# The second graph product sums the nodes in another order, and VectorE transposes A's blocks

### Which function is being tuned?

```python
def adjacent_mat(adj):
    adj = adj + jnp.eye(adj.shape[0])
    deg = jnp.sum(adj, axis=1)
    dinv = jnp.where(deg > 0, deg ** (-0.5), 0.0)
    return dinv[:, None] * adj * dinv[None, :]

h = relu(layernorm(x))
x = x + A @ (adjacent_mat((A + A.T) * 0.5) @ h)      # first and second graph product
h = relu(layernorm(x))
q, k, v = h @ W_q.T + b_q, h @ W_k.T + b_k, h @ W_v.T + b_v
z = (q @ k.T) / sqrt(512) * A
z = where(z == 0, -10000, z)
x = x + relu(softmax(z, axis=1) @ v)
```

### What does the change do?

Position k of strip m now stands for a node that is not m * 128 + k. A's 128 rows are landed by four transfers, each into 32 partitions, in runs of 2 KB: partition 32b + i gets the columns b * 512 to b * 512 + 511 of the rows i, 32 + i, 64 + i and 96 + i. VectorE's transpose of 32x32 blocks then gives, for each k-tile, 128 partitions that are the nodes b * 512 + 32m + k, with b from 0 to 3. TensorE's transposes of A are gone. The first product reads its strips of S with the same order of the nodes (runs of 32 columns, 512 apart), U is written to and read from such runs, and the column of half dinv is brought into that order through a scratch in DRAM. The weights' tiles and small rows in the same memory move to places that the order leaves free, and the products with them read and write in two levels.

```diff
+    def strip(tile, m):
+
+        return tile.rearrange("p t (b x) -> p t b x", b=4)[:, :, :, bass.ds(32 * m, 32)]
+
+    def blocks(tile):
+        return tile.rearrange("p t (b k) -> p t b k", b=4)
...
-    A_row = at("A_row", [P, 2, N], f32, REG_G)
+    A_blk = at("A_blk", [P, 2, N], f32, REG_G)
+    A_T = [at(f"A_T{b}", [P, QT, P], f32, REG_G + 60 * KB + 2 * KB * b) for b in range(2)]
...
+            with nc.allow_non_contiguous_dma(reason="2048 values, one a partition and tile"):
+                sp.wait_ge(hdinv_ready, 1)
+                sp.dma_start(dinv_dram.rearrange("(t p) -> p t", p=P), half_nodes[:, :]).then_inc(dinv_stored, 16)
+                sp.wait_ge(dinv_stored, 16)
+                for b in range(4):
+                    sp.dma_start(half_dinv[32 * b:32 * b + 32, :],
+                                 dinv_dram[b * D:(b + 1) * D].rearrange("(m k) -> k m", k=32)).then_inc(dinv_in, 16)
...
             def rows_in(m, j):
-                sp.dma_start(A_row[:, j, :], adj[ds(m * P, P), :]).then_inc(arow_in[j], 16)
+                for b in range(4):
+                    sp.dma_start(A_blk[32 * b:32 * b + 32, j, :].rearrange("i (g k) -> i g k", g=4),
+                                 adj[ds(m * P, P), b * D:(b + 1) * D].rearrange("(g i) k -> i g k", g=4))\
+                        .then_inc(arow_in[j], 16)
+
+            def x_load(m, j):
                 sp.dma_start(x_in[:, j, :], x[ds(m * P, P), :]).then_inc(xt_in[j], 16)
...
                 for j in range(2):
                     m = 2 * i + j
-                    sp.wait_ge(x1_ready, m + 1)
-                    sp.wait_ge(blocks_T, NQ * m + NQ)
+                    sp.wait_ge(at_ready, NQ * m + NQ)
                     rows_in(m + 2, j)
                     x1_store(m, j)
+                    x_load(m + 2, j)
...
                 for q in range(NQ):
-                    if q < NQ - 1:
-                        transposes(q + 1, j)
-                    elif not isinstance(m, int) or m < NT - 1:
-
-                        pe.wait_ge(arow_in[1 - j], arrived(m, j))
-                        transposes(0, 1 - j)
                     if q == 2 and (not isinstance(m, int) or m >= 1):
                         transpose_h(m - 1, 1 - j)
                     pe.wait_ge(lo_ready, NQ * m + RING2 + q + 1)
                     for k in range(QT):
                         t = QT * q + k
-                        u = U[:, :, t * P:(t + 1) * P]
-                        last = three(Y[j][:, :].rearrange("p (c n) -> p c n", c=QT), ring_hi[q % 2][:, k, :], ring_lo[q % 2][:, k, :],
+                        u = strip(U[:, :, :], t)
+                        last = three(Y[j][:, :].rearrange("p (c b k) -> p c b k", c=QT, b=4), ring_hi[q % 2][:, k, :], ring_lo[q % 2][:, k, :],
                                      u[:, 0:QT, :], u[:, QT:2 * QT, :], t == 0, t == NT - 1)
                     last.then_inc(ring_used, 1)
...
             def s_hi(m, q):
 
                 act.wait_ge(ring_used, NQ * m + q - 1)
-                nc.scalar.activation(ring_hi[q % 2][:, :, :], S[:, QT * q:QT * q + QT, ds(m * P, P)],
+                nc.scalar.activation(blocks(ring_hi[q % 2][:, :, :]), strip(S[:, QT * q:QT * q + QT, :], m),
                                      ACT.Copy).then_inc(hi_ready, 1)
...
+            def a_hi(m, q):
+
+                act.wait_ge(at_ready, NQ * m + q + 1)
+                act.wait_ge(ring_used, NQ * m + RING2 + q - 1)
+                nc.scalar.activation(ring_hi[q % 2][:, :, :], A_T[q % 2][:, :, :], ACT.Copy).then_inc(hi_ready, 1)
...
-                nc.scalar.activation(U[:, 0:QT, ds(m * P, P)], Y[j][:, :].rearrange("p (c n) -> p c n", c=QT), ACT.Copy,
-                                     scale=half_dinv[:, ds(m, 1)]).then_inc(u_hi_ready, 1)
-
-            act.wait_ge(hdinv_ready, 1)
+                nc.scalar.activation(strip(U[:, 0:QT, :], m), Y[j][:, :].rearrange("p (c b k) -> p c b k", c=QT, b=4),
+                                     ACT.Copy, scale=half_dinv[:, ds(m, 1)]).then_inc(u_hi_ready, 1)
...
+            act.wait_ge(dinv_in, 64)
             u_hi(0, 0)
...
+            def a_blocks(m, q, j):
+
+                n = NQ * m + q
+                if q == 0:
+                    dve.wait_ge(arow_in[j], 64 * (m // 2 + 1) if isinstance(m, int) else 32 * (m - j) + 64)
+                if not isinstance(m, int) or n >= 2:
+                    dve.wait_ge(hi_ready, n + RING2 - 1)
+                    dve.wait_ge(lo_ready, n + RING2 - 1)
+                nc.vector.transpose(A_T[q % 2][:, :, :].rearrange("p c (g i) -> p c g i", g=4),
+                                    A_blk[:, j, :].rearrange("p (g c k) -> p c g k", g=4, c=NT)[:, QT * q:QT * q + QT])\
+                    .then_inc(at_ready, 1)
+
+            def a_lo(m, q):
+
+                dve.wait_ge(hi_ready, NQ * m + RING2 + q + 1)
+                nc.vector.tensor_tensor(ring_lo[q % 2][:, :, :], A_T[q % 2][:, :, :], ring_hi[q % 2][:, :, :].bitcast(f32),
+                                        ALU.subtract).then_inc(lo_ready, 1)
...
+                if t == 4:
+                    nc.vector.scalar_tensor_tensor(half_nodes[:, :], dpow[:, :], 0.5, deg_pos[:, :], ALU.mult, ALU.mult)\
+                        .then_inc(hdinv_ready, 1)
                 if t in STAGE_AT:
                     s_lo_01(2 + STAGE_AT.index(t))
-            nc.vector.scalar_tensor_tensor(half_dinv[:, :], dpow[:, :], 0.5, deg_pos[:, :], ALU.mult, ALU.mult)\
-                .then_inc(hdinv_ready, 1)
...
             def phase2(m, j):
                 later = not isinstance(m, int) or m >= 1
-                t_lo(m, RING2, 1)
+                more = not isinstance(m, int) or m < NT - 1
+                a_blocks(m, 2, j)
+                a_lo(m, 1)
                 if later:
                     stats1(m - 1, 1 - j)
-                t_lo(m, RING2, 2)
+                a_blocks(m, 3, j)
+                a_lo(m, 2)
                 if later:
                     norm1(m - 1, 1 - j)
-                t_lo(m, RING2, 3)
+                if more:
+                    a_blocks(m + 1, 0, 1 - j)
+                a_lo(m, 3)
                 if later:
                     h_lo(m - 1, 1 - j)
-                if not isinstance(m, int) or m < NT - 1:
-                    t_lo(m + 1, RING2, 0)
+                if more:
+                    a_blocks(m + 1, 1, 1 - j)
+                    a_lo(m + 1, 0)
```

More of the change, by code:

```diff
@@ L39, in build @@
     x1_dram = nc.dram_tensor("x1_scratch", [N, D], f32).ap()
+    dinv_dram = nc.dram_tensor("dinv_scratch", [N], f32).ap()
     BASE = (nc.sbuf_base + 31) // 32 * 32
@@ L91, in build @@
     for name, n in (("neg_half", NT), ("deg", NT), ("deg_pos", NT), ("deg_min", NT), ("dpow", NT),
-                    ("half_dinv", NT), ("rstd0", NT), ("pos_rstd", NT), ("g_scale", NT), ("cbias", NT), ("bq_col", DT), ("bk_col", DT),
+                    ("half_nodes", NT), ("half_dinv", NT), ("rstd0", NT), ("pos_rstd", NT), ("g_scale", NT), ("cbias", NT), ("bq_col", DT), ("bk_col", DT),
                     ("qbias", DT), ("c0", 1), ("bqk", 1), ("bqk4", DT), ("bn", 12), ("mv", 4), ("vareps", 2), ("rstd", 2),
@@ L98, in build @@
     neg_half, deg, deg_pos, deg_min, dpow = (cols[k] for k in ("neg_half", "deg", "deg_pos", "deg_min", "dpow"))
+    half_nodes = cols["half_nodes"]
     half_dinv, pos_rstd, g_scale = (cols[k] for k in ("half_dinv", "pos_rstd", "g_scale"))
@@ L106, in build, with runs, halves, col @@
     W_r = at("W_r", [P, NT // 2, N], f32r, REG_S + 64 * KB)
+    def runs(row):
+        return row.rearrange("p (b x) -> p b x", b=4)
+    def halves(row, n):
+        return runs(row)[:, 2 * n:2 * n + 2, 0:2 * P].rearrange("p u (v k) -> p u v k", v=2)
+    def col(tile, a):
+        return tile[:, a // 2, a % 2, :]
+    def row4(tile):
+        return tile.rearrange("p (u v k) -> p u v k", u=2, v=2)
     def w_place(tensor, n, t):
-        return tensor[:, 2 * n + t // 2, (t % 2) * D:(t % 2 + 1) * D]
+        return halves(tensor[:, 2 * n + t // 2, :], t % 2)
     def w_tile(n, t):
@@ L118, in w_hi @@
     def w_hi(n, t):
-        return W_r[:, DT * n + t, 2 * D:3 * D]
+        return runs(W_r[:, DT * n + t, :])[:, :, 2 * P:3 * P].rearrange("p (u v) k -> p u v k", u=2)
     def bias_sum(n):
-        return W[:, 6, n * D:(n + 1) * D]
+        return halves(W[:, 6, :], n)
     def bias_lo(n):
-        return W_r[:, 6, n * D:(n + 1) * D]
+        return halves(W_r[:, 6, :], n)
     def bias_hi(n):
-        return W_r[:, 7, n * D:(n + 1) * D]
-    ones_r = W_r[:, 0, 3 * D:3 * D + P]
-    ones = W[:, 1, 3 * D:3 * D + P]
+        return halves(W_r[:, 7, :], n)
+    ones_r = W_r[:, 0, 3 * P:4 * P]
+    ones = W[:, 1, 3 * P:4 * P]
     ctx = ExitStack()
@@ L145, in build @@
         bias_in = sem("bias_in")
+        dinv_stored, dinv_in = sem("dinv_stored"), sem("dinv_in")
         w_in = sem("w_in")
@@ L165, in build @@
         hi_ready, lo_ready, ring_used = sem("hi_ready"), sem("lo_ready"), sem("ring_used")
```

(81 more changed lines are left out.)

### Where does the old version spend its time?

The page is one execution under the profiler, slowest core; times in us unless marked ns, Lnnn a source line. Parts: engine busy times, 40 slices in busy tenths (PEclk is TensorE's granted clock), DMA queues, the critical chain, the costliest instruction groups (busy, mean ns, idle before and its releaser), DMA issues.

```text
span 939.2 us, 12061 instructions
## 1 busy us (share of the span) xinstructions
PE 908.8 (97%) x4406; PEld 757.9 (81%) x4406; DVE 439.2 (47%) x921; ACT 244.8 (26%) x543; POOL 17.3 (2%) x28
## 2 busy tenths in 40 slices
PE   2879999999999999999999999999999999999997
PEld 2778888888888888888888888888888888888886
DVE  6685333345534444444454544444443444444442
ACT  0684222243222122222122122122222222222222
POOL 0110000000000000000000000000000000000000
PEclk9999999999999999999999999999999999999999
DMA  9930003000313233332110211112120111112200
GB/s 356 422 129 1 1 0 134 0 0 0 112 68 132 90 114 134 134 112 93 75 35 1 89 68 68 45 68 68 68 68 23 67 67 67 45 67 68 68 23 23
DMA packets 21106, 75.17 MB, mean 80 GB/s; under 512 B 3024, under 2 KB 3024, under 8 KB 14928
## 3 DMA queue, kind: packets, MB, share of 16 engines
q1 hardware_dynamic: 21072, 74.72, 22.1%
HBM read 66.33 MB, written 8.39 MB: 80 GB/s over the span
## 4 chain that ended last, share of the span: by engine, by line
PE 94%; DMA 3%; SPq 2%; ACT 1%; DVE 0%; issue 0%; DVEq 0%; ACTq 0%
PE bank L217 28%; PE bank L219 28%; PE bank L218 28%; PE bank L385 3%; PE bank L478 3%; DMA S<-in_adj 3%; SPq L227 2%; PE bank L308 1%; PE bank L319 1%; PE bank L397 1%; ACT S L568 0%; SPq L229 0%; PE bank L327 0%; PE bank L328 0%; DVE G_lo L811 0%
## 5 line engine op out<-in xcount | busy, mean ns | idle before, releaser
L559 ACT ACTIVATE ring_hi<-bank 128x512 fp32r<-128x512 f32 x128 | 74.9, 598 | 394.6 <-PE bank L385 160.3
L737 DVE TENSOR_TENSOR ring_lo<-bank,ring_hi 128x512 fp32r<-128x512 f32 x128 | 86.9, 689 | 180.6 <-ACT ring_hi L559 180.6
L217 PE MATMUL bank<-U,ring_hi 128*128 128x512 f32 x256 | 105.6, 412 | 0.0
L217 PE MATMUL bank<-G_hi,ring_hi 128*128 128x512 f32 x256 | 100.3, 392 | 4.8 <-DVE G_lo L811 4.8
L217 PE MATMUL bank<-V,ring_hi 128*128 128x512 f32 x256 | 102.8, 402 | 0.0
L217 PE MATMUL bank<-HT,q_T 128*128 128x512 f32 x256 | 101.0, 395 | 0.0
L219 PE MATMUL bank<-U,ring_lo 128*128 128x512 f32 x256 | 100.6, 393 | 0.0
L218 PE MATMUL bank<-G_lo,ring_hi 128*128 128x512 f32 x256 | 100.3, 392 | 0.0
L219 PE MATMUL bank<-G_hi,ring_lo 128*128 128x512 f32 x256 | 100.2, 391 | 0.0
L219 PE MATMUL bank<-V,ring_lo 128*128 128x512 f32 x256 | 100.1, 391 | 0.0
L218 PE MATMUL bank<-U,ring_hi 128*128 128x512 f32 x256 | 100.1, 391 | 0.0
(11 more groups left out here) (127 smaller groups left out, 1321.1 us busy)
## 6 DMA issues: line engine op xcount, KB each, us to landing
S<-in_adj SPq DMA_DIRECT2D x16, 1024.0 KB, 20.9
A_row<-in_adj SPq DMA_DIRECT2D x16, 1024.0 KB, 5.3
adj_row<-in_adj SPq DMA_DIRECT2D x15, 1024.0 KB, 4.8
H<-in_x SPq DMA_DIRECT2D x4, 1024.0 KB, 13.8
x_in<-in_x SPq DMA_DIRECT2D x16, 256.0 KB, 5.5
x_scratch<-x_out SPq DMA_DIRECT2D x16, 256.0 KB, 5.6
x_in<-x_scratch SPq DMA_DIRECT2D x16, 256.0 KB, 2.7
x<-x_out SPq DMA_DIRECT2D x16, 256.0 KB, 2.0
```

Source lines behind the costliest of these rows:

```text
L217: nc.tensor.matmul(pe_out, hi_l, hi_r, start=first, stop=False)
L559: nc.scalar.activation(ring_hi[q % 2][:, :, :], TB[q % 2][:, :].rearrange("p (k n) -> p k n", k=QT), ACT.Copy).then_inc(hi_ready, 1)
L737: nc.vector.tensor_tensor(ring_lo[q % 2][:, :, :], TB[q % 2][:, :].rearrange("p (k n) -> p k n", k=QT), ring_hi[q % 2][:, :, :].bitcast(f3 ...
```

### What were the times without the change?

| what | us |
|---|---|
| time, median of 3 | 941.5 (941.18 to 941.55) |
| span of the profiled execution | 939.2 |
| TensorE (PE) busy | 908.8 (97%) |
| VectorE (DVE) busy | 439.2 (47%) |
| ScalarE (ACT) busy | 244.8 (26%) |
| share of L385 (A's transposes) in the chain that ended last | 3.0% |
| A's rows in the second product, 1 MB: issue to landing | 5.3 |
| x's rows there, 256 KB: issue to landing | 5.5 |

### What did the forecast say?

TensorE was taken to bound the kernel in the second graph product: 941.5 less 29.4 for its transposes is 912.1, with 0.4 for small waits 912.5 us. The range was 909.5 to 921, with a chance of 0.88 for faster.

### Faster or slower?

Run time went down by 2.4%.

The change makes the kernel faster: 919.19 us (918.05 to 919.51) beside 941.34 us (941.14 to 941.55) for the kernel before, a ratio of 0.976 with a 95% interval from 0.9746 to 0.9774. That is 22.2 us less; 29 were forecast, and the time lies inside the forecast range.

A forecast was written before the change was run, and what follows sets the result against it.

The forecast's parts named there:

- What bounds the kernel: Second graph product, 275 to 475 us: TensorE is busy in all 200.00 us, VectorE 94.25 us, so TensorE's queue sets the end.
- What leaves: Second product: four A transposes ahead of every twelve matmuls, 0.46 us each time, 64 times, 29.4 us saved on TensorE.
- What was taken to cost nothing and did not: Second product's matmuls: same number and columns, moving operand read in runs of 32 elements, taken to cost nothing.
- What VectorE takes on: Four 128x512 block transposes a row tile, 0.7 us each; VectorE then works 9.0 us a tile, which fits.
- slack of under a microsecond: VectorE in each row tile, behind the layer-norm statistics: under a microsecond to spare, so some tiles may wait.
- The length of a row tile: Second product: a row tile takes 13.2 us before the change and was to shorten to about 11.0 us.
- The trip of the scales through DRAM: Can start about 70 us, wanted at about 88 us; two transfers at 5.5 us take 11 us, 4-byte pieces maybe slower.
- The strongest way to the other side: If a block transpose took 2.0 us, VectorE would need 14.2 us a row tile and the kernel end near 958 us.
- waits in some row tiles: Row tiles of the second product: some may wait for VectorE; 0.4 us for small waits is in the sum.
- a late arrival of the scales: Scales coming late from their trip through DRAM would cost a few microseconds once.

### Why the forecast had the direction right and the gain 7 us too large

The measured outcome has one main cause: TensorE is busy all through the second graph product, and the change takes 256 transposes out of its queue. With dummy transposes put back into the changed kernel, it took 946.7 us and not 919.2, 27.5 us more. The gain stayed at 22.2 us because TensorE's matmuls there became 9 ns slower each, 7.0 us in all.

- What bounds the kernel. The forecast said that TensorE's queue sets the end in this stage. It held: after the change TensorE is still busy in 170.00 of 170.00 us of the second product.
- What leaves. Four transposes cost 0.46 us, 64 groups 29.4 us, by the distances of the matmuls around them. This term was right to within 2 us: the changed kernel with U read in unbroken runs took 912.2 us beside 941.9 us for the kernel before, 29.7 us less, and the transposes put back cost 27.5 us.
- What was taken to cost nothing and did not. The forecast had the moving operand "read in runs of 32 elements, which I take to cost nothing". This is the step that failed. The matmuls then start 0.237 us apart and not 0.228; 768 of them cost 7.0 us, shown by the time of 912.2 us when nothing but the place of these reads was changed. The rows before could not show it, since there U was read in runs of 128 and G in one run of 512. A bound could have been written down, though: every 10 ns on a matmul are 7.7 us here, a quarter of the gain, so the one thing that changed for the busiest engine deserved a term in the range.
- What VectorE takes on. It was forecast at 0.7 us for a block transpose of 128x512; it takes 0.71 us. That it fits was right: with the transposes cut to a sixteenth the kernel took 919.1 us, the same as 919.2 within the spread of the runs. The forecast's slack of under a microsecond never turned into a wait that repeats. The length of a row tile was a slip: 13.2 us less four times 0.46 is 11.4 and not 11.0, and it became 11.8 us (345.69 to 357.51 between two transposes of the layer norm's result) for the slower matmuls. The sum didn't use it.
- The trip of the scales through DRAM. The forecast had it done in 11 us; the store alone needed 10.7 us to land, and the trip ended at 84.3 us, nearly 15 us after its start. It was wanted at 88.5 us, so it cost nothing. The term was too small, with no effect.
- The strongest way to the other side, a block transpose of 2.0 us, did not come: it is 0.71 us.
- The range. That the time lies inside it, 909.5 to 921, is in part luck. The forecast named waits in some row tiles and a late arrival of the scales as losses that could come on top; neither cost anything that was measured, and the 7.0 us came from the reads of U, for which the range had no term.

On the block transposes the Trainium skill says in "Vector Engine (DVE) Microarchitecture Reference", section "3.8 The reshape front-end and per-opcode configuration", that the 32x32 transpose keeps up one element per cycle and lane. The traces fit a steady rate: 512 elements a lane take 0.71 us, beside 0.69 us for a plain subtraction of that size, and 32 elements a lane, with the transposes cut to a sixteenth, take 0.21 us; the 480 elements between cost 0.50 us, about 1 ns each.

The small rest: the changed kernel gained 22.2 us, and 29.7 - 7.0 is 22.7. The kernel before took 941.3 us beside the one and 941.9 us beside the other, a difference of 0.5 us that covers this rest.

### What carries over to other kernels?

When one engine is busy without a break, as TensorE is here, work moved from it to one with time to spare is worth its price in that engine's queue, read from the distance between starts around it and not from the mean duration of the records. But look at what the move does to the operands that the busy engine still reads: here a changed layout took back a quarter of the gain, in steps of 9 ns that no wait shows. Compare the durations of the same instruction before and after, and go by the median: with U in runs of 16 elements the smallest fell to 382 ns while the median rose from 389 to 407 ns and the kernel lost 9 us. If the median moved, change only what the instruction reads in a run of its own, as here, before another engine is blamed.

### What did the runs show of the hardware?

Float32 matmuls of 128x128 by 512 columns that follow one another at full clock (granted share 1.00) start 0.227 to 0.228 us apart when their moving operand comes in runs of 64 or 128 elements, or in one run. With runs of 32 it is 0.237 us, whether the runs begin 256 bytes or 2 KB apart (919.3 and 919.2 us for the kernel). With runs of 16 it is 0.241 us in the mean, and the kernel took 921.2 us.

The Trainium skill says in "SBUF — State Buffer", section "Door 1: The DMA port swizzle (why `[64,N]` ≈ `[32,N]`)", that SBUF has lines of 16 bytes, that accesses to one line run at full rate when at least two hit it, and that each crossing to a new line pays a penalty. By that rule runs of 32 or 16 float32 elements, which fill eight or four whole lines, cross as many lines as an unbroken run and would cost the same, so that the kernel would take 912.2 us with either. The measurement differs, 919.2 and 921.2 us, and decides.

Four transposes of 128x128 take 0.43 to 0.46 us of TensorE's queue (27.5 us over 64 groups when they were put back, 0.46 us by the distances before the change), about two matmuls of 512 columns, though their records show 0.60 us for the four and 0.39 us for one such matmul. The records overlap, so neither number is the price.
